# Attention probabilities and o turned in 32 by 32 blocks by VectorE instead of TensorE, and projection slots that hold one Q, one K and one V tile

## The chip, the cores and the metric

One core of a Trainium2 chip runs the whole program in one launch. The metric is the device time of an execution in microseconds, lower is better; the kernel before was timed in 3 runs.

## What is computed

x is 2 x 1024 tokens of 1024 features, in float32. Attention here is *across the 32 heads of one token*, not across tokens: for each token a 32 x 32 score matrix, a threshold, a softmax, and a 32 x 32 product with v.

```python
q = (x @ Wq.T + bq).reshape(B, S, 32, 32)      # k, v likewise
scores = einsum('bshd,bsgd->bshg', q, k) / sqrt(32)
scores = where(scores > 0.001, scores, -inf)
attn   = softmax(scores, axis=-1)
o      = einsum('bshg,bsgd->bshd', attn, v).reshape(B, S, 1024)
x1     = layernorm(x + o @ Wo.T + bo)
g, u   = x1/128 @ w_gate.T, x1/128 @ w_up.T    # 2752 inner features
inter  = trunc(clip(silu(g) * u * 128, -128, 127))
down   = trunc(clip(inter @ w_down.T * 128, -128, 127))
out    = layernorm(x1 + down)
```

## The kernel before

Matmuls of float32 operands are done as three products of fp32r halves: every operand is split into a high part (ScalarE, a cast) and a low part (VectorE, a subtraction). The program has three stages. Each engine has its own instruction order, written out by hand, and the engines meet through counting semaphores; nothing plans the order at run time.

**Projection loop.** The 2048 tokens are four chunks of 512. For each chunk 24 tiles of 128 output features (8 each of Q, K, V) are computed, transposed (features on partitions, tokens along the free dimension). Three slots (`tile_ps0..2`, `w_raw/w_hi/w_lo`) take three tiles per iteration, so 8 iterations make a chunk and 32 the stage. ScalarE adds the bias while it copies a tile out of PSUM into `stage`, and SP stores that to a scratch in DRAM. The weight features are ordered so that row d*32+h is feature d of head h.

**Attention.** When a chunk is stored, SP loads it back in two halves (`load_half`): the chunk is cut into four groups of 128 tokens, group j on partitions 32j to 32j+31, and within it feature d is the partition and (head, token) the free dimension. A batch is 16 tokens from each of the four groups, so 64 tokens ("16 quads"): 8 batches a chunk, 32 in all. Attention runs LAG = 10 iterations behind the projections, one batch (b = it - 10) an iteration. For a batch:

- GpSimd packs q and v token by token (`q_pack`, `v_pack`, L446, L451). ScalarE places k block-diagonally (`k_diag`, four copies, L500).
- TensorE computes the scores of a quad against the block-diagonal k (`scores`, L749). Quad t = 4u + c writes partitions 32c to 32c+31, so that `scores_ps` has on a partition (c, head), and along the free dimension (u, group j, head).
- VectorE runs the softmax (L648 to L662, ScalarE the exponential at L505) and turns v in 32 x 32 blocks into `v_diag` (`place_v`, L641).
- `turn_probs` (L758): TensorE transposes the probabilities in four 128 x 128 blocks into `probs_ps`; ScalarE copies them to `probs_t` (L509).
- `probs_by_v` (L768): the products with v, into `pv_ps`; ScalarE copies them to `o_rows` (L513).
- `turn_o` (L776), one iteration later: TensorE turns the rows back with four transposes into `o_ps`; ScalarE copies them to `o_out` (L521), which SP stores once a chunk (`store_o`).

TensorE's order in an iteration is scores(b), tile 0, `turn_o(b-1)`, tile 1, `turn_probs(b)`, tile 2, `probs_by_v(b)`. ScalarE's is exponential, k placement, then for each slot the stage copy and the split of the next weights, with the three copies named above after slots 0, 1 and 2. VectorE's is softmax and `place_v`, then the low parts of the three weight slots (L631). At a chunk's last iteration x of the next chunk is split on ScalarE and VectorE (L481, L626).

**Tail.** The last ten batches don't fit beside the loop. Batch 22 runs by itself; then eight steps project o to x1 (`project`, L821) one tile of 128 tokens each, with one batch each. Such a step is, on TensorE: scores, three k of the projection, `turn_o(b-1)`, `turn_x1` of the tile before, three k, `turn_probs(b)`, two k, `probs_by_v(b)`. On ScalarE: exponential, k placement, high part of the next tile's o (L576), copy of o, copy of the turned x1, copy of the probabilities, copy of the rows of o, the square root of the norm. On VectorE: softmax and `place_v`, low part of the next o (L690), then bias and residual sum (L702, waits for the projection), statistics and normalization (L705 to L711). TensorE may overwrite `proj_ps` for the next tile when L702 has read it. The last batch stands beside the first tile of the following stage (`start["project"]`, L1025), which takes its first two operands through `split_hi` (ScalarE) and `split_lo` (VectorE); `split_hi` waits until q, k and v of all batches are packed, since their buffers are overlaid.

**The rest** (from 778 us to the end) is projection of the other tiles, gate, up and down products and the final norm. The change doesn't touch it.

## Time and profile before

| what | value |
|---|---|
| device time, 3 runs | median 2146.32 us (2145.72 to 2149.58) |
| profiled execution | span 2140.4 us from first to last instruction (the only time shown of it) |
| median above that span | 5.9 us |
| busy | TensorE 2083.0, VectorE 1019.3, ScalarE 790.8, GpSimd 128.5 us |
| projection loop without attention | up to 174.4 us |
| projection loop with batches 0 to 21 | 174.4 to 602.3 us |
| tail, batches 22 to 30 | 602.3 to 761.4 us |
| last batch beside the next stage | 761.4 to 778.1 us |

PE is TensorE's matmuls, PEld its weight loads, DVE VectorE, ACT ScalarE, POOL GpSimd, SP the engine that issues the DMAs. The chain of waits is followed back from the last instruction: at each point it names what the rest was waiting for. "issue" in it is time in which an engine waited for nothing that the profile shows. A grouped row gives busy time and the mean of one instruction; TensorE's overlap, so their sum is more than the time they take.

### The profile page before, as it was taken

To read this page: it belongs to the slowest core of one execution; us is meant where nothing else is said; L and a number is where in the kernel's file an instruction comes from. 1 tells how busy PE (TensorE), PEld (TensorE's weight loads), DVE (VectorE), ACT (ScalarE), POOL (GpSimd) and SP (SyncE) were. 2 spreads that over 40 slices of the span, in tenths; PEclk is the share of its full clock that TensorE was granted. 3 is DMA by queue.
4 is the path that set the end of the run, shared out by engine and by line. 5 is a ranking of instruction groups with operands and counts; after the bars stand their busy time and mean duration, and the time that the engine had idled before them with its cause. 6 is when DMAs were issued, how large, how long until landed. Compare 5 with 4: busy or idle time off the path is not lost.

```text
span 2140.4 us, 28600 instructions
## 1 busy us (share of the span) xinstructions
PE 2083.0 (97%) x11136; PEld 1711.9 (80%) x11136; DVE 1019.3 (48%) x1247; ACT 790.8 (37%) x876; POOL 128.5 (6%) x86
## 2 busy tenths in 40 slices
PE   8999999999968999999999999999999999999997
PEld 7878888888857878888888888887788888888885
DVE  3234564565456757343434344466434343434546
ACT  3236666666556743222222222222322222222222
POOL 0001111111112222000000000000000000000000
PEclk9999999999989999999999999999999999999998
DMA  6468569468376367211111112513311111113222
GB/s 203 142 195 235 161 171 232 157 182 212 103 218 181 139 199 249 92 49 49 49 49 49 49 49 82 168 68 113 111 49 49 49 49 49 49 49 133 82 68 92
DMA packets 199880, 249.95 MB, mean 117 GB/s; under 512 B 107280, under 2 KB 156560, under 8 KB 196368
## 3 DMA queue, kind: packets, MB, share of 16 engines
q1 hardware_dynamic: 199824, 249.18, 38.2%
q8 instruction: 38, 0.62, 0.1%
q14 instruction: 18, 0.15, 0.0%
HBM read 190.43 MB, written 58.72 MB: 116 GB/s over the span
## 4 chain that ended last, share of the span: by engine, by line
PE 95%; DVE 3%; issue 1%; ACT 1%; DMA 0%; ACTq 0%; POOL 0%; DVEq 0%; POOLq 0%
PE bank L1616 43%; PE tile_ps L737 25%; PE bank L1638 13%; PE bank L1025 4%; PE proj_ps L821 3%; PE bank L1651 2%; PE pv_ps L768 2%; PE scores_ps L749 1%; PE probs_ps L758 1%; PE o_ps L776 1%; DVE wo_lo L717 0%; DVE x_lo L626 0%; PE bank L1592 0%; PE bank L1669 0%; PE turn_ps L832 0%
## 5 line engine op out<-in xcount | busy, mean ns | idle before, releaser
L1616 PE MATMUL bank<-xt_hi,slot_hi 128*128 128x512 f32 x1376 | 424.1, 389 | 1.3 <-DVE slot_lo L1347 0.7
L1616 PE MATMUL bank<-xt_lo,slot_hi 128*128 128x512 f32 x1376 | 423.7, 389 | 0.0
L1616 PE MATMUL bank<-xt_hi,slot_lo 128*128 128x512 f32 x1376 | 423.6, 389 | 0.0
L1347 DVE TENSOR_TENSOR slot_lo<-raw,slot_hi 128x1024 fp32r<-128x1024 f32 (+2 forms) x124 | 162.3, 1309 | 377.8 <-ACT slot_hi L1189 234.0
L737 PE MATMUL tile_ps<-x_hi,w_hi 128*128 128x512 f32 x768 | 307.2, 400 | 9.4 <-DVE x_lo L626 9.2
L1616 PEld LDWEIGHTS bank<-xt_hi,slot_hi 128*128 128x128 f32 x1376 | 257.9, 188 | 55.3 <-issue 1.1
L1616 PEld LDWEIGHTS bank<-xt_hi,slot_lo 128*128 128x128 f32 x1376 | 258.3, 188 | 53.7
L1616 PEld LDWEIGHTS bank<-xt_lo,slot_hi 128*128 128x128 f32 x1376 | 258.3, 188 | 53.7
L737 PE MATMUL tile_ps<-x_hi,w_lo 128*128 128x512 f32 x768 | 300.6, 391 | 0.0
L737 PE MATMUL tile_ps<-x_lo,w_hi 128*128 128x512 f32 x768 | 299.9, 390 | 0.0
L631 DVE TENSOR_TENSOR w_lo<-w_raw,w_hi 128x1024 fp32r<-128x1024 f32 x96 | 122.7, 1278 | 278.6 <-ACT w_hi L488 278.4
L1189 ACT CAST slot_hi<-raw 128x1024 fp32r<-128x1024 f32 x86 | 90.1, 1047 | 353.2 <-PE bank L1616 343.8
L1435 DVE TENSOR_TENSOR val<-bank,silu 128x1024 f32<-128x1024 f32 x42 | 51.4, 1225 | 310.5 <-PE bank L1616 310.5
L1638 PE MATMUL bank<-inner,slot_hi 128*128 128x512 f32 x616 | 191.7, 393 | 0.0
L1638 PE MATMUL bank<-inner,slot_lo 128*128 128x512 f32 x588 | 182.4, 391 | 0.0
L737 PEld LDWEIGHTS tile_ps<-x_hi,w_hi 128*128 128x128 f32 x768 | 144.6, 188 | 43.2 <-DVE w_lo L631 7.5
L737 PEld LDWEIGHTS tile_ps<-x_hi,w_lo 128*128 128x128 f32 x768 | 144.5, 188 | 31.4
L737 PEld LDWEIGHTS tile_ps<-x_lo,w_hi 128*128 128x128 f32 x768 | 144.8, 189 | 28.2
L1246 ACT ACTIVATE silu<-bank 128x1024 f32<-128x1024 f32 (+1 forms) x44 | 45.2, 1028 | 293.6 <-PE bank L1616 293.6
L500 ACT COPY k_diag<-k_in 32x512 f32 (+1 forms) x128 | 141.8, 1108 | 20.4 <-POOL q_pack L446 12.7
L537 ACT ACTIVATE stage<-tile_ps,bias 128x512 f32<-128x512 f32 x96 | 66.1, 689 | 191.3 <-PE tile_ps L737 187.4
L1638 PEld LDWEIGHTS bank<-inner,slot_hi 128*128 128x128 f32 x616 | 115.0, 188 | 24.6
(122 smaller groups left out, 2161.5 us busy)
## 6 DMA issues: line engine op xcount, KB each, us to landing
w_raw<-in_w_qkv SPq DMA_DIRECT2D x96, 512.0 KB, 3.4
raw<-in_w_gu SPq DMA_DIRECT2D x86, 512.0 KB, 3.3
qkv_scratch<-stage SPq DMA_DIRECT2D x96, 256.0 KB, 2.8
raw<-in_w_d SPq DMA_DIRECT2D x32, 704.0 KB, 4.1
q_in<-qkv_scratch SPq DMA_DIRECT2D x32, 256.0 KB, 6.5
k_in<-qkv_scratch SPq DMA_DIRECT2D x32, 256.0 KB, 9.3
v_in<-qkv_scratch SPq DMA_DIRECT2D x32, 256.0 KB, 12.2
o_scratch<-o_out SPq DMA_DIRECT2D x16, 512.0 KB, 7.7
```

What stands on the lines that cost most here:

```text
L500: last = nc.scalar.copy(k_diag[g, :, j, :], k_in[g, half, :, t].rearrange("p a h t -> p t (a h)"))
L537: nc.scalar.activation(stage[s], tile_ps[s][:], ACT.Identity, bias=bias[:, bass.ds(m, 1)]).then_inc(tile_staged[s], 1)
L631: nc.vector.tensor_tensor(w_lo[s][:], w_raw[s][:], w_hi[s][:].bitcast(F32), ALU.subtract).then_inc(w_ready[s], 1)
L737: last = nc.tensor.matmul(tile_ps[s][:], w[s][:, k, :], x[:, k, :], start=(k == 0 and n == 0), stop=(k == KT - 1 and n == 2))
L821: last = nc.tensor.matmul(proj_ps[:, n * 512:(n + 1) * 512], o[u][:, k, :], w[:, k, n * 512:(n + 1) * 512], start=(k == 0 and m == 0), sto ...
L1025: last = nc.tensor.matmul(proj_ps[u][:, n * 512:(n + 1) * 512], o[u][:, k, :], w[:, k, n * 512:(n + 1) * 512], start=(k == 0 and m == 0), ...
L1189: nc.scalar.copy(slot_hi[gate_slot(chunk, u)][:, 0:KT, :], raw[u][:, 0:KT, :]).then_inc(w_hi_ready[u], 1)
L1246: nc.scalar.activation(silu[0:rows, :], gate_ps[chunk][0:rows, :], ACT.Silu, scale=1.0 / 128.0).then_inc(silu_ready, 1)
L1347: return nc.vector.tensor_tensor(dst, src, hi.bitcast(F32), ALU.subtract)
L1435: nc.vector.tensor_tensor(val[r, :], up_ps[r, :], silu[r, :], ALU.mult).then_inc(product, 1)
L1616: last = nc.tensor.matmul(ps[:, h * 512:(h + 1) * 512], w[s][:, k, :], xt[:, k, h * 512:(h + 1) * 512], start=(k == 0 and m == 0), stop=(k ...
L1638: last = nc.tensor.matmul(down_ps[chunk][u][:, half * 512:(half + 1) * 512], w[s][:, c, :], inner[:, h * PIECE + c, half * 512:(half + 1) ...
```

## The change

Quads are numbered anew. A group of 128 tokens is looked at as (half a, column block c, y) with 4 blocks of 16 tokens in a half, and a batch takes 4 consecutive tokens u from each of the 4 blocks c, and not 16 consecutive ones. V is stored with its group index and its block index exchanged (the stage copy of the V slot does it, in two activations). With this, turning each 32 x 32 block of the probabilities in place gives what the product with v needs, and the turned rows of o land where `o_out` wants them. So VectorE's 32 x 32 block transpose replaces TensorE's 128 x 128 ones:

- `turn_probs` and ScalarE's `copy_probs` go. `softmax` ends with a VectorE transpose `probs` to `probs_t` (128x512), ahead of `place_v`.
- `turn_o` moves from TensorE to VectorE (128x512, straight out of `pv_ps` into `o_turn`), and ScalarE's `copy_rows` goes. In the loop it stands behind the low part of slot 0 of the next iteration; in the tail behind `place_v`. `probs_by_v(b)` now waits for `turn_o(b-1)`.
- The copies into `q_pack`, `v_pack`, `k_diag` and `o_out` get permuted patterns with one more dimension. `copy_o` moves behind slot 1, and in the tail behind `take_x1t`.
- `tile_ps` slots: slot 0 takes the Q tiles, slot 1 K, slot 2 V; weight and scratch rows are indexed to match.
- `probs_by_v` keeps its place behind the three tiles; the wait for the identity moves behind the loop.

```diff
+    o_halves = m["o_out"][:].rearrange("p h (a c y) -> p h a c y", a=2, c=4)
+    by_rows = [m[n][:].rearrange("p a h (c y) -> p a h c y", c=4) for n in ("q_in", "k_in")]
+    by_cols = m["v_in"][:].rearrange("p a h (j y) -> p a h j y", j=4)
...
-                row = at(sp, (it - ITERS * chunk) * (SLOTS * P) + s * P)
+                row = at(sp, (it - ITERS * chunk) * P + s * HID)
                 tile = qkv_dram[chunk, :, bass.ds(row, P), :].rearrange("b p t -> p b t")
-                weights = None if load_tile is None else at(sp, load_tile + s)
+                weights = None if load_tile is None else at(sp, load_tile + s * KT)
...
-            t = bass.ds((i - half * (BATCHES // 2)) * QUADS, QUADS)
+            t = bass.ds((i - half * (BATCHES // 2)) * 4, 4)
 
             pool.wait_ge(scores_done, b)
-            nc.gpsimd.tensor_copy(q_pack[:], q_in[:, half, :, t].rearrange("p h t -> p t h")).then_inc(q_packed, 1)
+            nc.gpsimd.tensor_copy(q_pack[:].rearrange("p (u c) h -> p c u h", c=4),
+                                  by_rows[0][:, half, :, :, t].rearrange("p h c u -> p c u h")).then_inc(q_packed, 1)
             if between:
                 between()
 
             pool.wait_ge(v_packed, b)
-            nc.gpsimd.tensor_copy(v_pack[:], v_in[:, half, :, t].rearrange("p h t -> p t h")).then_inc(v_copied, 1)
+            nc.gpsimd.tensor_copy(v_pack[:].rearrange("p (u j) h -> p j u h", j=4),
+                                  by_cols[:, half, :, :, t].rearrange("p h j u -> p j u h")).then_inc(v_copied, 1)
...
+            t = bass.ds((b % (BATCHES // 2)) * 4, 4)
             for j in range(4):
                 g = slice(32 * j, 32 * j + 32)
-                last = nc.scalar.copy(k_diag[g, :, j, :], k_in[g, half, :, t].rearrange("p a h t -> p t (a h)"))
+                last = nc.scalar.copy(k_diag[g, :, j, :].rearrange("p (u c) h -> p c u h", c=4),
+                                      by_rows[1][g, half, :, :, t].rearrange("p a h c u -> p c u (a h)"))
             last.then_inc(k_placed, 1)
...
-        def copy_probs(b):
-            act.wait_ge(probs_turned, b + 1)
-            nc.scalar.copy(probs_t[:], probs_ps[:]).then_inc(probs_copied, 1)
-
-        def copy_rows(b):
-            act.wait_ge(pv_done, b + 1)
-            nc.scalar.copy(o_rows[:], pv_ps[:]).then_inc(pv_copied, 1)
-
         def copy_o(b, first_chunk=False):
             act.wait_ge(o_turned, b + 1)
             if not first_chunk:
 
                 act.wait_ge(o_stored, (b // BATCHES) * 64)
-            t = bass.ds((b % BATCHES) * QUADS, QUADS)
-            nc.scalar.copy(o_out[:, :, t].rearrange("p h t -> p t h"), o_ps[:]).then_inc(o_copied, 1)
+            half = bass.ds(b // (BATCHES // 2) % 2, 1)
+            t = bass.ds((b % (BATCHES // 2)) * 4, 4)
+            nc.scalar.copy(o_halves[:, :, half, :, t].rearrange("p h a c u -> p (a u) c h"),
+                           o_turn[:].rearrange("p (u c) h -> p u c h", c=4)).then_inc(o_copied, 1)
...
-                m = (it - ITERS * chunk) * SLOTS + s
-                nc.scalar.activation(stage[s], tile_ps[s][:], ACT.Identity,
-                                     bias=bias[:, bass.ds(m, 1)]).then_inc(tile_staged[s], 1)
+                n = bass.ds((it - ITERS * chunk) + s * KT, 1)
+                if s < SLOTS - 1:
+                    nc.scalar.activation(stage[s], tile_ps[s][:], ACT.Identity,
+                                         bias=bias[:, n]).then_inc(tile_staged[s], 1)
+                else:
+
+                    for h in range(2):
+                        last = nc.scalar.activation(
+                            stage[s].rearrange("p (c h j y) -> p h j c y", c=4, h=2, j=4)[:, h],
+                            tile_ps[s][:].rearrange("p (j h c y) -> p h j c y", j=4, h=2, c=4)[:, h],
+                            ACT.Identity, bias=bias[:, n])
+                    last.then_inc(tile_staged[s], 1)
                 if split:
                     split_w(s, it + 1)
-                if before and s == 0:
+                if before and s == 1:
                     copy_o(b - 1, not o_used)
-                if att and s == 1:
-                    copy_probs(b)
-                if att and s == 2:
-                    copy_rows(b)
...
-            copy_o(b - 1)
             if not isinstance(t, int) or t > 0:
                 take_x1t(t - 1, 1 - u)
-            copy_probs(b)
+            copy_o(b - 1)
             if last:
                 start["split_hi"](act, 0)
-            copy_rows(b)
...
+        def turn_o(b):
+
+            dve.wait_ge(pv_done, b + 1)
+            dve.wait_ge(o_copied, b)
+            nc.vector.transpose(o_turn[:], pv_ps[:]).then_inc(o_turned, 1)
...
+            dve.wait_ge(softmax_step, step + SOFTMAX_STEPS)
+
+            dve.wait_ge(pv_done, b)
+            nc.vector.transpose(probs_t[:], probs[:]).then_inc(probs_turned, 1)
             place_v(b)
 
-        def iteration(chunk, it, split, att, x_changes):
+        def iteration(chunk, it, split, att, before, x_changes):
             if att:
                 softmax(it - LAG)
-            if split:
-                for s in range(SLOTS):
-                    if x_changes and s == SLOTS - 1:
-                        split_x(chunk + 1)
+            for s in range(SLOTS):
+                if x_changes and s == SLOTS - 1:
+                    split_x(chunk + 1)
+                if split:
                     split_w(s, it + 1)
+                if before and s == 0:
+                    turn_o(it - LAG - 1)
 
         split_w(0, 0)
         split_x(0)
@@ -680,10 +688,14 @@
         for first, count, chunk, new_x, next_x, split, att in SEGMENTS:
             if first == LAG:
                 dve.wait_ge(zeroed, 2)
-            loop(dve, first, count, lambda it: iteration(chunk, it, split, att, next_x), peel=int(first in (0, LAG)))
+                iteration(chunk, first, split, True, False, False)
+                first, count = first + 1, count - 1
+            loop(dve, first, count, lambda it: iteration(chunk, it, split, att, att, next_x),
+                 peel=int(first == 0))
...
             softmax(t + (TAIL + 1))
+            turn_o(t + TAIL)
             if last:
                 start["split_lo"](dve, 0)
             else:
@@ -726,6 +739,8 @@
             norm(t, u)
         tail(dve, step)
         softmax(ATT_BATCHES - 1)
+        for b in (ATT_BATCHES - 2, ATT_BATCHES - 1):
+            turn_o(b)
...
-        def turn_probs(b):
-
-            pe.wait_ge(softmax_step, (b + 1) * SOFTMAX_STEPS)
-            pe.wait_ge(probs_copied, b)
-            for u in range(4):
-                last = nc.tensor.transpose(probs_ps[:, 4 * u:4 * u + 4, :], probs[:, 4 * u:4 * u + 4, :], ident[:])
-            last.then_inc(probs_turned, 1)
-
         def probs_by_v(b):
             pe.wait_ge(v_packed, b + 1)
-            pe.wait_ge(probs_copied, b + 1)
-
-            pe.wait_ge(pv_copied, b)
-            for t in range(QUADS):
-                u, c = divmod(t, 4)
-                last = nc.tensor.matmul(pv_ps[32 * c:32 * c + 32, 4 * u:4 * u + 4, :], probs_t[:, t, :],
-                                        v_diag[:, t, :, :], start=True, stop=True)
+            pe.wait_ge(probs_turned, b + 1)
+
+            pe.wait_ge(o_turned, b)
+            for n in range(QUADS):
+                u, j = divmod(n, 4)
+                last = nc.tensor.matmul(pv_ps[32 * j:32 * j + 32, 4 * u:4 * u + 4, :], probs_t[:, n, :],
+                                        v_diag[:, n, :, :], start=True, stop=True)
             last.then_inc(pv_done, 1)
 
-        def turn_o(b):
-            pe.wait_ge(pv_copied, b + 1)
-            pe.wait_ge(o_copied, b)
-            for u in range(4):
-                last = nc.tensor.transpose(o_ps[:, 4 * u:4 * u + 4, :], o_rows[:, 4 * u:4 * u + 4, :], ident[:])
-            last.then_inc(o_turned, 1)
-
-        def iteration(chunk, it, new_x, att, before):
+        def iteration(chunk, it, new_x, att):
 
             b = it - LAG
             if att:
@@ -786,26 +786,18 @@
 
                 pe.wait_ge(tile_staged[s], it)
                 tile(s, new_x and s == 0, chunk)
-                if before and s == 0:
-                    turn_o(b - 1)
-                if att and s == 1:
-                    turn_probs(b)
-                if att and s == 2:
-                    probs_by_v(b)
+            if att:
+                probs_by_v(b)
...
             project(t, u, range(0, 3), first)
-            turn_o(b - 1)
             if not first:
                 turn_x1(t - 1, 1 - u)
-            project(t, u, range(3, 6), first)
-            turn_probs(b)
-            project(t, u, range(6, KT), first).then_inc(proj_done, 1)
+            project(t, u, range(3, KT), first).then_inc(proj_done, 1)
             probs_by_v(b)
...
         start["project"](pe)
-        turn_o(b - 1)
         turn_x1(FT - 1, 1)
-        turn_probs(b)
         probs_by_v(b)
-        turn_o(b)
```

## Rows read from the trace of the kernel before

**Rows 1.** The page's head and its summary of the chain by engine.

```profile
span 2140.4 us, 28600 instructions
...
PE 95%; DVE 3%; issue 1%; ACT 1%; DMA 0%; ACTq 0%; POOL 0%; DVEq 0%; POOLq 0%
```

**Rows 2.** Chain of waits, one loop iteration (start us, us, what).

```profile
465.81 1.01 PE pv_ps L768 x32
...
467.69 5.67 PE tile_ps L737 x24
...
473.36 0.44 PE o_ps L776 x4
...
479.30 0.44 PE probs_ps L758 x4
...
479.74 5.49 PE tile_ps L737 x24
```

**Rows 3.** Chain of waits, tail, first three steps.

```profile
634.01 8.30 issue
...
642.31 1.94 PE pv_ps L768 x32
...
674.75 7.55 issue
...
685.95 4.67 PE proj_ps L821 x18
```

**Rows 4.** Stretches: busy us (instructions) by engine, granted clock, DMA share, GB/s.

```profile
602.30:690.00 87.70, 60.04 (x529) 49.39 (x530) 52.43 (x73) 51.87 (x59) 20.42 (x13) 0.86 0.86 236
```

**Rows 5.** Chain of waits, first iteration with a batch.

```profile
175.39 11.11 PE tile_ps L737 x48
```

**Rows 6.** Groups by line, forms apart (busy us, mean ns, idle before).

```profile
L758 PE MATMUL probs_ps<-ident,probs 128*128 128x128 f32 x128 | 19.8, 278 | 5.9 <-DVE probs L662 5.9
...
L509 ACT COPY probs_t<-probs_ps 128x512 f32<-128x512 f32 x32 | 19.0, 592 | 0.0
...
L500 ACT COPY k_diag<-k_in 32x512 f32 x88 | 97.7, 1111 | 6.1 <-POOL q_pack L446 5.3
...
L537 ACT ACTIVATE stage<-tile_ps,bias 128x512 f32<-128x512 f32 x96 | 66.1, 689 | 191.3 <-PE tile_ps L737 187.4 <-DMA qkv_scratch<-stage 3.4
```

**Rows 7.** Timeline of VectorE in the iteration of rows 2 (start us, us, instruction, idle before).

```profile
468.74 0.68 DVE L648 TENSOR_REDUCE s_max<-scores_ps 128x16 f32<-128x512 f32 x1
...
473.75 2.85 DVE L641 STREAM_TRANSPOSE v_diag<-v_pack 32x512 f32<-32x512 f32 x4
...
479.89 1.22 DVE L631 TENSOR_TENSOR w_lo<-w_raw,w_hi 128x1024 fp32r<-128x1024 f32 x1 [3.29 <-ACT w_hi L488]
```

**Rows 8.** Timeline of ScalarE in the tail.

```profile
635.51 4.26 ACT L500 COPY k_diag<-k_in 32x512 f32<-32x512 f32 x4 [7.43 <-POOL q_pack L446]
...
641.59 0.63 ACT L509 COPY probs_t<-probs_ps 128x512 f32<-128x512 f32 x1
...
678.88 1.04 ACT L576 CAST first_o_hi<-x 128x1024 fp32r<-128x1024 f32 x1 [8.30 <-DMA x<-o_scratch]
```

**Rows 9.** Timeline of VectorE in the tail.

```profile
681.10 1.22 DVE L702 TENSOR_TENSOR y_tok<-proj_ps,x_tok 128x1024 f32<-128x1024 f32 x1
...
711.06 2.08 DVE L690 TENSOR_TENSOR first_o_lo<-x,first_o_hi 128x1024 fp32r<-128x1024 f32 x1 [0.26 <-ACT first_o_hi L576]
...
714.42 1.22 DVE L702 TENSOR_TENSOR y_tok<-proj_ps,x_tok 128x1024 f32<-128x1024 f32 x1 [1.29 <-PE proj_ps L821]
...
743.99 1.23 DVE L702 TENSOR_TENSOR y_tok<-proj_ps,x_tok 128x1024 f32<-128x1024 f32 x1 [1.05 <-PE proj_ps L821]
```

**Rows 10.** Chain of waits, end of the tail and last batch.

```profile
761.38 11.28 PE bank L1025 x48
...
778.10 11.00 PE bank L1025 x48
```

**Rows 11.** Timeline of VectorE, softmax of the last batch.

```profile
769.50 0.69 DVE L662 TENSOR_TENSOR probs<-s_keep,s_inv 128x512 f32<-128x512 f32 x1
```

More of the change, by code:

```diff
@@ L174, in memory @@
         sb(attention, "v_diag", [P, QUADS, 4, HD])
-        for name in ("q_pack", "v_pack", "s_shift", "s_exp", "s_keep", "probs", "probs_t", "o_rows"):
+        for name in ("q_pack", "v_pack", "s_shift", "s_exp", "s_keep", "probs", "probs_t", "o_turn"):
             sb(attention, name, [P, QUADS, HEADS])
@@ L369, in sync @@
             for n in range(2):
-                iteration(chunk, first + ITERS - 2 + n, None if last else n * SLOTS)
+                iteration(chunk, first + ITERS - 2 + n, None if last else n)
         for s in range(SLOTS):
@@ L617, in scalar @@
         take_x1t(FT - 1, 1)
-        copy_probs(b)
-        copy_rows(b)
         copy_o(b)
@@ L788, in iteration @@
                 tile(s, new_x and s == 0, chunk)
-                if before and s == 0:
-                    turn_o(b - 1)
-                if att and s == 1:
-                    turn_probs(b)
-                if att and s == 2:
-                    probs_by_v(b)
+            if att:
+                probs_by_v(b)
         for first, count, chunk, new_x, next_x, split, att in SEGMENTS:
-            if first == LAG:
-                pe.wait_ge(bias_in, 48)
-            if new_x or first == LAG:
-                iteration(chunk, first, new_x, att, att and first > LAG)
+            if first == LAG or new_x:
+                iteration(chunk, first, new_x, att)
                 first, count = first + 1, count - 1
-            loop(pe, first, count, lambda it: iteration(chunk, it, False, att, att),
-                 peel=int(first == LAG + 1))
+            loop(pe, first, count, lambda it: iteration(chunk, it, False, att), peel=int(first == LAG + 1))
+        pe.wait_ge(bias_in, 48)
         scores(TAIL, TAIL * SOFTMAX_STEPS)
-        turn_o(TAIL - 1)
-        turn_probs(TAIL)
         probs_by_v(TAIL)
```

26 lines of the change are left out of this document (10 added, 16 removed).

## Prediction, made before the changed kernel ran

> **What bounds the kernel now.** I read the page's summary of the chain of work that ended last first: it runs through TensorE (PE) for 95% of the 2140.4 us span [rows 1]. So an instruction taken off TensorE is worth its place in the queue, and work that is given to VectorE or ScalarE costs something only where TensorE ends up waiting. That has to be read stage by stage, and three stages hold attention batches: 22 iterations of the projection loop (174 to 602 us, batches 0 to 21), a tail of a bare batch and eight output-projection steps (602 to 761 us, batches 22 to 30), and the last batch beside the first tiles of the next stage (761 to 778 us).
>
> In the projection loop the chain of waits is TensorE alone: a batch's products with v (1.01 us), scores, a tile, four turns of o in 0.44, a tile, four turns of probabilities in 0.44, a tile [rows 2]. Nothing but TensorE is in it apart from the two chunk changes, where x is split. In the tail it isn't so: "issue" stalls of 8.30 and 7.55 us stand ahead of the products with v [rows 3], and the clock granted over 602 to 690 us is 0.86 of full [rows 4]. The products behind a stall take 1.94 us instead of 1.01, i.e. TensorE at its lower level (1.2 instead of 2.4 GHz) right after standing still [rows 2, 3].
>
> **What the turns cost TensorE.** One group of four turns takes 0.44 us of the chain. The tile behind it takes 5.49, while a tile directly behind a tile takes 11.11 - 5.67 = 5.44 [rows 2, 5]. So a group is worth 0.44 + 0.05 = 0.49 or a little more, and an iteration 0.99. 21 iterations have both groups and the first one has only the turn of probabilities: 21 x 0.99 + 0.49 = 21.3 us. I put no loss against it in the matmuls with v: their number, shapes and 32-column placement stay, only the order in which quads go to quadrants changes, and they were behind the last tile already.
>
> A trap lies in the grouped rows: each turn of probabilities shows 278 ns busy [rows 6], 1.1 us for a group. But TensorE's instructions overlap, and the chain advances 0.11 us for each. The Trainium skill (TensorE: Matmul & The Clock Gate, Part 4: PE-mode transpose) states about 275 ns for one 128x128 transpose inside a kernel; the busy rows agree with that, the chain doesn't charge it. By that figure the loop alone would give 43 groups x 1.1 = 47 us; I go by the chain.
>
> **What is added.** VectorE turns 128x512 f32 twice for each batch (probabilities out of SBUF, o out of PSUM). The trace has no such form. The nearest row is its turn of v, four of 32x512 in 2.85 us (0.71 each), which together cover 128 partitions [rows 7]. Lower end 0.69 us (partitions side by side, as s_max over 128x512, [rows 7]), upper end 2.85 (one quadrant after the other). I take 0.70: the reduction takes on 128 partitions what the turn takes on 32. The second one reads PSUM; s_max reads the scores from PSUM in 0.68 [rows 7], so no surcharge.
>
> The Trainium skill (VectorE: DVE Perf Modes, The three transpose paths) gives 311 ns for 128x128 in bf16 on VectorE. Four of those blocks would be an estimated 1.24 us for 128x512; in the tail that would add about 1.1 us a step on top of what follows, some 5 us in all. No row here shows a 128-partition turn, and I stay with 0.70.
>
> ScalarE loses two copies of 0.59 us per batch [rows 6]. It gets the V tile in two 128x256 activations instead of one 128x512; between half and all of the present 0.69 each, so 0 to 0.7 us more [rows 6]. Net it has less to do. Its k placement (4 x 1.11 us, [rows 6]) and the o copy get a third free dimension with the same inner stride (64 and 128 elements), and so do GpSimd's two copies, which lie off the chain in the loop. The bounds: unchanged, or once more the step that separates a straight copy from a strided one (0.59 against 1.11, [rows 6]), about 1.6 for each copy. I take unchanged, since the inner step is what differs between those two. SP issues the same DMAs with the same sizes in the same order, to other rows of the scratch and from other weight tiles; 0.
>
> **Does the loop hide it?** Per batch the new waits are: products with v wait for the turned probabilities, for v, and for the turn of the previous o. The last one is queued on VectorE behind softmax, the v turns and w_lo of slot 0, which waits in its turn for ScalarE's k placement. In the worst iteration, where the k placement came late, w_lo starts at 479.89 and ends at 481.1 [rows 7]; plus 0.7 for the first turn if it is pushed along, plus 0.7 for the second: 482.5. The products with v are due when the third tile ends, 485.23 now and 484.2 with the turns gone [rows 2]. It holds with 1.7 us to spare. Queued behind that turn are w_lo of slots 1 and 2, needed an iteration later. So the loop stage keeps its whole 21.3 us. At the chunk changes TensorE waits for x, which hangs on the last tile's end, and that moves with it.
>
> **The tail.** The 8.30 us stall isn't TensorE's: ScalarE stood 7.43 us for GpSimd's q_pack (a load), then placed k, split o, copied o, and came to the copy of the probabilities only at 641.59 [rows 3, 8]. With VectorE turning them that dependence is gone, and so it is at 674.75, where the copy stood behind a split of o that waited 8.30 us for its load [rows 8]. What is late next is the load itself: the output projection of that tile needs o split on both engines, and the sum of the tile before it (VectorE, 681.10 to 682.3) [rows 9]. TensorE began it at 685.95 [rows 3]; now it can at 682.3. That is 3.65 us. The load is issued after the store of an earlier o, which comes an estimated 0.9 us earlier (the normalization no longer waits for the table load behind the copy of the rows of o). Against this, TensorE has now stood still right ahead of the projection, so the lower clock falls on it and not on products with v and scores: -1.7 us (half of the 3.6 us from 642.31 to the projection's start, [rows 3]). And two groups fewer until the end of that step: +0.97. Together 3.8. The gain at the first stall doesn't add: both loads come when they come.
>
> From there on steps are 14.8 us (714.42 to 743.99 is two), bound by TensorE with little room: VectorE waits 1.29 and 1.05 us for the projection, and is in its own work or its own waits for the other 13.75 [rows 9]. It gets 1.44 (two turns with gaps), and the split of o, which takes 2.08 us beside GpSimd's v_pack [rows 9] against 1.22 for the same form alone (w_lo, [rows 7]), gets back an estimated 0.4, because the turn of o now stands beside v_pack; 0.25 of idle ahead of that split goes. 13.75 + 1.44 - 0.4 - 0.25 = 14.55, while TensorE needs 14.8 - 0.99, so about 13.8. So the bound passes to VectorE, and of the 0.99 of a step only 0.25 is kept: three steps, 0.8 us.
>
> In the last step the chain leads over VectorE's v turns, GpSimd, ScalarE, VectorE's split and sum to the next stage's first matmul [rows 10]. The turn of probabilities stands ahead of the v turns: -0.7. The turn of o lies beside GpSimd. After that, between 761.38 and 778.10 [rows 10] three groups (1.3 us) and a copy go from TensorE's chain, but VectorE must now do the turn of the last o before it splits the next stage's second tile, and that waits for the last products with v. Counted from 761.34: probabilities 8.9 (770.2, [rows 11]), turned 9.6, v turned 12.4, o turned 13.1, products 14.2, last o turned 14.95, split 16.2, against 16.7 now: 0.5 won.
>
> Tail in all: 3.8 + 0.8 - 0.7 + 0.5 = 4.4. Everything behind is bound by TensorE (matmuls of L1616 and on) and not touched.
>
> **Sum.** 21.3 + 4.4 = 25.7 us off the profiled execution's span of 2140.4, so 2114.7. The median of the runs is 5.9 above that span (2146.32), which I take for what lies around the span and the spread of executions; so I forecast 2120.6, rounded 2120.5.
>
> **Rivals.**
> A. The tail gives everything back, and some of the loop (VectorE's turns 1.2 to 1.8 us, or slowed beside GpSimd as the split is, or strided copies dearer). At 1.3 us each a tail step is 15.7, and three steps (1.2 each), the one before them (0.5), the last (0.6) and the end (1.2) lose 6 us; at 1.8 it is twice that: 2126 to 2132. For it: VectorE has 1 us of room there [rows 9]. Against: its 128x512 rows take 0.69. 9 in 100, half of it still inside my range.
> B. Slower: the turns go quadrant by quadrant, 2.85 us each. In the loop this is just hidden. In the tail VectorE's step grows to 13.75 - 0.25 + 5.7 = 19.2 us: 4.4 more in each of three steps, 1 in the stalled one, 4 ahead of it through a later store and load of o, 3 in the last and 4 at the end, 25 in all against 21.3 won in the loop: 2150. It decides from about 2.6 us per turn. 4 in 100: only the fourfold v turn speaks for it, and that is four instructions.
> C. It does more than I count: the clock doesn't fall ahead of the projection, and the first stall's gain is kept since the loads start from earlier events (4 to 8 us more): 2112 to 2116. For it: both stalls are ScalarE's order. Against: the load was the late one. 9 in 100.
> D. Turns cost TensorE their busy time (1.1 us a group, 64 groups): 70 us less, 2076. The chain contradicts it: 1 in 100.
> The forecast itself, 77 in 100, with 2116 to 2125 as its own bounds.
>
> **Numbers.** The likeliest is 2120.5. The range takes in most of A and C: 2113 to 2128. A difference under 0.2% (4.3 us) can't be told from none. Faster by more than that 93 in 100, within it 3 (A at its far end or B with a smaller price), slower 4 (B).
>
> **What would show it.** Right, if the loop's chain of waits has no turn in it and an iteration takes 18.5 us (now 19.5); if VectorE's new transposes take 0.70; if the issue stalls at 634 and 675 are gone, with TensorE waiting for a split of o or the sum instead; and if tail steps are about 14.55 with TensorE waiting for VectorE. Wrong, if products with v in the loop wait for the turn of o, if a 128x512 turn takes over 1 us, or if ScalarE's or GpSimd's permuted copies have grown.

## The result and the profile after

| | before | after |
|---|---|---|
| device time, median | 2146.02 us (2143.33 to 2149.58) | 2119.84 us (2116.81 to 2121.57) |
| ratio to before | | 0.9882 [0.9868, 0.9897] |
| profiled execution: time, span | -, 2140.4 us | 2119.98, 2118.2 us |
| loop, first scores to last stage copy | 174.31 to 602.32 = 428.0 us | 175.51 to 584.40 = 408.9 us |
| from the last stage copy to the eighth sum of the tail (start to start) | 157.8 us | 153.0 us |
| from the last stage copy to the end of the next stage's second tile | 186.8 us | 182.4 us |

The change wins 26 us, 1.2%; 2120.5 was forecast. When both kernels were timed again side by side (2120.18 against 2144.9, ratio 0.9886 [0.9869, 0.9902]), it was 24.7 us. The two profiled executions differ by 22.2 us: 19.1 in the loop and 4.35 behind it, less 1.2 that the new one's execution lost ahead of the first batch, where no changed instruction runs (TensorE's first matmul at the full clock starts at 13.5 us, at 10.7 in the trace of before, and between 10.9 and 13.9 in the others).

The page's head, its busy times and its summary of the chain by engine:

```profile
span 2118.2 us, 28132 instructions
...
PE 2057.7 (97%) x10880; PEld 1689.9 (80%) x10880; DVE 1062.0 (50%) x1311; ACT 767.2 (36%) x844; POOL 134.0 (6%) x86
...
PE 87%; DVE 4%; SPq 4%; DMA 2%; issue 1%; ACT 1%; ACTq 0%; DVEq 0%
```

TensorE's share of the chain fell from 95 to 87% [rows 1]. What took it over stands in the tail: up to the third sum SP's queue and the loads of o behind it, from the fourth sum on VectorE. The chain of waits over a loop iteration (start us, us, what), which answers to [rows 2]:

```profile
454.99 0.44 PE pv_ps L775 x16
455.43 0.87 PE scores_ps L764 x32
456.30 16.55 PE tile_ps L752 x72
472.85 1.01 PE pv_ps L775 x32
473.86 1.10 PE scores_ps L764 x32
474.96 16.54 PE tile_ps L752 x72
```

Three tiles stand together and no turn is among them. From one batch's products with v to the next is 18.66 us (491.51 - 472.85) where I forecast 18.5. Now the grouped rows, forms apart (busy us, mean ns | idle before), which answer to [rows 6] and [rows 7]:

```profile
L637 DVE STREAM_TRANSPOSE v_diag<-v_pack 32x512 f32<-32x512 f32 x128 | 88.6, 692 | 1.3
...
L670 DVE STREAM_TRANSPOSE probs_t<-probs 128x512 f32<-128x512 f32 x32 | 22.8, 711 | 1.1
L644 DVE STREAM_TRANSPOSE o_turn<-pv_ps 128x512 f32<-128x512 f32 x32 | 22.7, 710 | 1.6 <-PE pv_ps L775 1.3
...
L540 ACT ACTIVATE stage<-tile_ps,bias 128x256 f32<-128x256 f32 x64 | 26.7, 469 | 62.9 <-PE tile_ps L752 62.9
...
L502 ACT COPY k_diag<-k_in 32x512 f32 x88 | 98.3, 1118 | 8.0 <-POOL q_pack L446 7.2
```

The term on which the sign hung is settled by two of them: 128x512 is turned in 0.71 us, out of SBUF and out of PSUM alike, and 32x512 in 0.69, so at this free length 128 partitions cost what 32 do. The k placement with its extra dimension takes 1.118 (1.111 before), and two half activations of the V slot come to 0.94 for 0.69 before.

But TensorE waits in places that the prediction passed over. Its waits (us in total, times, longest):

```profile
PE pv_ps L775 <- DVE o_turn L644: 14.2, 3, 9.0
PE proj_ps L813 <- DVE y_tok L714: 9.5, 4, 6.2
...
PE scores_ps L764 <- issue: 4.8, 1, 4.8
```

Two of the three waits for the turn of o (8.98 and 3.38 us) belong to the tail's first batches. There the first stall of [rows 3] has not gone but split up: 3.38 us ahead of the products with v, 4.84 ahead of the next scores, which start at 622.22, when ScalarE's placement of k has ended. As before the change, that placement was late because GpSimd's `q_pack` waited for a load:

```profile
617.88 4.25 ACT L502 COPY k_diag<-k_in 32x512 f32<-32x512 f32 x4 [8.41 <-POOL q_pack L446]
```

and 2.53 ahead of the next projection. The bare batch's products with v begin 10.8 us behind the last stage copy, for 9.7 before, and the first sum of the tail comes 1.2 us later than before.

The third wait is in the loop, in the iteration where SP stores a chunk of o. ScalarE's timeline there, and then VectorE's and TensorE's in one view each:

```profile
356.89 0.69 ACT L535 ACTIVATE stage<-tile_ps,bias 128x512 f32<-128x512 f32 x1 [6.00 <-DMA qkv_scratch<-stage]
358.49 1.05 ACT L490 CAST w_hi<-w_raw 128x1024 fp32r<-128x1024 f32 x1 [0.90 <-DMA w_raw<-in_w_qkv]
```

```profile
359.57 1.23 DVE L627 TENSOR_TENSOR w_lo<-w_raw,w_hi 128x1024 fp32r<-128x1024 f32 x1 [7.15 <-ACT w_hi L490]
360.71 0.71 DVE L644 STREAM_TRANSPOSE o_turn<-pv_ps 128x512 f32<-128x512 f32 x1
```

```profile
361.56 1.08 PE L775 MATMUL pv_ps<-v_diag,probs_t 128*32 128x128 f32 x32 [1.80 <-DVE o_turn L644]
```

SP spent 5.99 us on issuing that store, so the store of a stage tile and the next weights behind it in its queue came late. The wait passes from ScalarE's stage copy over the high part and the low part of the weights to the turn of o, which only stands behind them, and on to the products with v: 1.80 us.

The kernel before has the same store, but it did not stand at the same place. SP's timeline before, then after:

```profile
341.91 6.54 SPq L350 DMA_DIRECT2D o_scratch<-o_out  x4
```

```profile
341.70 5.99 SPq L350 DMA_DIRECT2D o_scratch<-o_out  x4
```

The next iteration's scores start at 349.34 before and at 342.15 after. So the store began 7.4 us ahead of that iteration before, and 0.45 us ahead of it in the new kernel. SP issues it when the last copy of o of the chunk has ended (341.88 and 341.67), and the change moved `copy_o` from behind slot 0 to behind slot 1. Before, the first stage copy of that iteration waited for no store (357.90), and its w_lo started 11.1 us behind the scores (360.48); now it starts 17.4 us behind them (359.57). No run put `copy_o` back to its old place, so that this is the whole of it isn't shown.

### The profile page after: what moved, and what is told of

Read it like the earlier page. It is cut to its first block, busy times and chain, and to the rows that moved or that the text cites. A ratio compares the mean times of both kernels' runs of the same rounds, so it can differ in the third digit from the quotient of the medians.

```text
span 2118.2 us, 28132 instructions
## 1 busy us (share of the span) xinstructions
PE 2057.7 (97%) x10880; PEld 1689.9 (80%) x10880; DVE 1062.0 (50%) x1311; ACT 767.2 (36%) x844; POOL 134.0 (6%) x86
## 4 chain that ended last, share of the span: by engine, by line
PE 87%; DVE 4%; SPq 4%; DMA 2%; issue 1%; ACT 1%; ACTq 0%; DVEq 0%
PE bank L1602 44%; PE tile_ps L752 22%; PE bank L1624 13%; PE bank L1011 4%; PE bank L1637 2%; DMA x<-o_scratch 1%; SPq L324 1%; PE pv_ps L775 1%; PE scores_ps L764 1%; SPq L341 1%; PE proj_ps L813 1%; DVE v_diag L637 1%; SPq L350 1%; SPq L389 1%; DMA w_raw<-in_w_qkv 1%
## 5 line engine op out<-in xcount | busy, mean ns | idle before, releaser
L1624 PE MATMUL bank<-inner,slot_lo 128*128 128x512 f32 x588 | 182.4, 391 | 0.0
L502 ACT COPY k_diag<-k_in 32x512 f32 (+1 forms) x128 | 142.6, 1114 | 23.5 <-POOL q_pack L446 15.6
L1624 PEld LDWEIGHTS bank<-inner,slot_lo 128*128 128x128 f32 x588 | 110.4, 188 | 24.2
```

Of the source, the lines that this page charges most:

```text
L502: last = nc.scalar.copy(k_diag[g, :, j, :].rearrange("p (u c) h -> p c u h", c=4), by_rows[1][g, half, :, :, t].rearrange("p a h c u -> p ...
L1624: last = nc.tensor.matmul(down_ps[chunk][u][:, half * 512:(half + 1) * 512], w[s][:, c, :], inner[:, h * PIECE + c, half * 512:(half + 1) ...
```

## Experiments

Two theories. **By place** (mine): a turn is worth what TensorE's queue advances over it, 0.49 us a group, and what VectorE got costs only where VectorE leads. The **rivals** of it: the groups' busy time counts (1.1 us a group), or the tail carries the gain (one of its two stalls was gone, the other split up), or something else that the change brought does it (V halves, order of quads, copies).

**1. TensorE's turns put back in the loop of the new kernel**, as matmuls whose result is unused (the edit in short, as all that follow):

```diff
 # e1, TensorE's loop iteration, behind tiles 0 and 1
+    if att and s < 2:      # not behind tile 0 of the first batch
+        for u in range(4):
+            nc.tensor.transpose(idle_ps[:, 4*u:4*u+4, :], ident[:], ident[:])
```

> The changed kernel, with TensorE doing as many 128x128 turns in the loop as before (43 groups of four, of the identity into a bank that nobody reads); VectorE's turns stay. Theory, that the loop's gain is the turns' place in TensorE's queue (0.49 us a group): 21 us slower than the changed kernel, about 2141, and tiles behind a group 5.49 instead of 5.44 us. Rival, that the gain came from the waits on ScalarE's copies that went with the turns: these stay gone, so under 5 us slower, about 2120 to 2125. Rival, that a turn costs its busy time (1.1 us a group): 47 us slower, about 2167.

Measured: 2139.56 us (2136.73 to 2141.26, 10 runs), ratio to before 0.9979 [0.9969, 0.9989]. The chain of waits of one iteration:

```profile
467.36 5.67 PE tile_ps L753 x24
473.02 0.44 PE idle_ps L792 x4
473.46 5.50 PE tile_ps L753 x24
...
479.39 5.47 PE tile_ps L753 x24
484.87 1.01 PE pv_ps L776 x32
```

This is the pattern of [rows 2] again, and it costs 19.7 us against after's median: 43 groups, 0.46 us each. The loops of the two traces give 0.47: the turns take 15.2 us from start to start, and the tiles 5.2 more than in after. So nearly the whole gain is the place in TensorE's queue; with it given back, 4.2 us are left against before, timed beside it at 2143.78 (2.4 to 6.6 by the interval), which is the tail's share and agrees with the traces' 4.35. The busy-time rival would have asked for 47 us. On the Trainium skill's figure (TensorE: Matmul & The Clock Gate, Part 4: PE-mode transpose, about 275 ns for one transpose): the busy time of one agrees with it [rows 6], and the place in the queue that this run measures is 0.11.

**2. The tail alone**: the kernel before, with VectorE's turns in batches 22 to 31 only. Its quads keep their old numbers, so o is not right for these batches; the work is the same.

```diff
 # e2: before, but in the tail
+    softmax ends with  dve.transpose(probs_t, probs)
+    dve.transpose(o_rows, pv_ps)          # turn_o
-    tensor turn_probs, turn_o;  scalar copy_probs, copy_rows
```

> The kernel before, with only batches 22 to 31 turned by VectorE (the numbering of quads is the old one, so o and what follows is not right for those batches). Theory, that loop and tail add up (loop 19 to 21, tail and end 4.4 us): 4 to 5 us faster than before, about 2141.5, with both stalls ahead of the products with v gone. Rival, that the tail only gives back what the loop won (VectorE as the new bound): no faster than before, 2146 or slower.

Measured: 2141.59 us (2140.02 to 2145.46), ratio 0.9991 [0.9982, 1.0001]: 2.2 us, not told from none by its interval. The trace says why it is less than 4: up to the eighth sum it is 3.93 us ahead of before; then both of its first next-stage tiles began at TensorE's lower level (granted clock 0.87 over each). The chain:

```profile
759.51 12.86 PE bank L1024 x48
...
776.40 12.83 PE bank L1024 x48
```

Before they took 11.28 and 11.00 [rows 10]. Its loop was also 1.3 us longer than before's in that execution, ahead of the first edited batch. So the tail alone wins about 4 and can lose half of it to the clock at its end. Experiment 1 and this one give the tail from two sides: 4.2 and 2.2, the second with an interval from none to 3.9.

**3. Both of VectorE's turns doubled** in the new kernel (the first of each pair signals a semaphore of its own and is waited for).

> The changed kernel, with each of VectorE's two new turns done twice in a row. Theory, that VectorE bounds the tail from the fourth step on and nothing else depends on it: 1.5 us more in each of three steps, 1.5 in the last, 1.5 to 2 at the end and up to 1.5 at a stalled step, so 8 to 9 us slower than the changed kernel, about 2128.5, of which the loop gives at most 1.5 (one iteration, where the products with v already waited 1.80 us for the turn of o). Rival, that TensorE still bounds everywhere and VectorE's turns are free: within 2 us, 2118 to 2122. Rival, that the turns also cost in every iteration of the loop: over 30 us slower.

Measured: 2134.42 us (2129.94 to 2136.55), ratio 0.9955 [0.9939, 0.9972]; 14.6 us more than after. The trace puts 2.6 in the loop, 9.5 up to the eighth sum and 3.2 behind it. TensorE's waits:

```profile
PE pv_ps L780 <- DVE o_turn L647: 30.3, 12, 10.5
```

In the loop the extra 1.4 us an iteration stay hidden but for four iterations. In the tail they don't: steps of 15.6 us instead of 14.4, and one of 17.69 and one of 19.63. Those two are each 2 us longer than the doubling explains, which is most of what the run has above the 8 to 9 expected. They hold something I hadn't counted, in VectorE's timeline of the first:

```profile
699.97 0.16 DVE L726 RECIPROCAL rstd<-root 128x1 f32<-128x1 f32 x1 [0.36 <-ACT root L610]
700.17 2.93 DVE L728 TENSOR_SCALAR y_tok<-y_tok,moments,rstd 128x1024 f32<-128x1024 f32 x1
```

The normalization takes 0.81 us in most steps and 2.93 here, where GpSimd's x + bias began at 700.15, 0.02 us ahead of it, and lasted 2.40. In after's own trace the normalization at 681.47 came first: it took 0.81, and GpSimd's, from 681.67, took 2.87 instead of 2.4. Whichever starts first keeps the way; which of them it is changes with the execution, of the plain new kernel too. In the trace of after again GpSimd's began at 678.89, and the normalization was the late one:

```profile
678.96 2.88 DVE L723 TENSOR_SCALAR y_tok<-y_tok,moments,rstd 128x1024 f32<-128x1024 f32 x1
```

That step took 16.44 us instead of 14.4. So doubling a cost on an engine that leads can add more than the cost, and this run doesn't size the turns: it shows that VectorE leads the tail. (The Trainium skill, GPSIMD Engine Reference, Specifications: GpSimd shares its SBUF interfaces with VectorE, for some VectorE instructions. These rows agree; the turns of o show none of it: in after 15 of the 32 stand beside a GpSimd instruction, and none took over 0.76.)

**4. The turn of o ahead of softmax in the loop**, against the 1.80 us stall.

```diff
 # e4, VectorE's loop iteration
+    if before: turn_o(it - LAG - 1)
     softmax(it - LAG)
     split_w(0, it + 1)
-    if before: turn_o(it - LAG - 1)
```

> The changed kernel, with the turn of the previous o ahead of the softmax in the loop and not behind the low part of slot 0 (tail unchanged). Theory, that the 1.80 us stall of the products with v at 361.6 us comes from the turn's place behind a late weight load: that stall goes, 1 to 2 us faster than the changed kernel, about 2118.3. Rival, that products with v then wait for something else that is as late (v turns pushed back by 0.7 us, or the slot's weights for the next tile): same time, and the wait shows at the next tile.

Measured: 2118.74 us (2117.40 to 2119.45), ratio 0.9886 [0.9869, 0.9902]. The wait is gone from its trace and the loop takes 406.7 us, 21.3 less than before; but by the medians it can't be told from after. The two later versions with this move (v1, v2) show no such wait either; of the six traces with the turn in its old place and all else as after in the loop (after, after again, e5 to e8), five show one.

**5 to 7. Three places behind the loop**, each an edit of the new kernel.

```diff
 # e5, VectorE, last batch
-    turn_o(30); turn_o(31); ...; start["split_lo"](dve, 1)
+    turn_o(30); start["split_lo"](dve, 1); turn_o(31)
 # e6, SP: the load of o for the third tile goes ahead of the
 # last half chunk's load
+    load_o(2, 0)
     load_half(CHUNKS - 1, 1)
 # e7, TensorE, fourth projection of the tail
+    24 matmuls 128x512 into idle_ps, ahead of its waits
```

> The changed kernel, with the low part of the next stage's second tile (slot_lo, VectorE) ahead of the turn of the last batch's o and not behind it. Theory, that the end of the tail lost 1 us where I forecast 0.5 won because that split stood behind a turn that waits for the last products with v: TensorE's 2.13 us wait at 752 us goes, 2.0 us faster than the changed kernel, and 3.5 if the 48 matmuls behind it then also take 11.3 and not 12.8 us (granted clock); 2116 to 2118. Rival, that the wait's end only moves to another operand of that tile: same time as the changed kernel.

> The changed kernel, with the load of o for the third tile of the tail issued ahead of the twelve loads of the last half chunk, not behind them. Theory, that loads and not TensorE or VectorE set the first three tail steps: the wait of 3.1 us for that load goes, the store of o and the load behind it come about 4 us earlier, and the third sum (77.6 us behind the loop's end) comes 2 to 4 us earlier: 2116 to 2118. Rival, that VectorE's chain sets them (its idle ahead of the split is 1.9 us there): under 0.5 us faster. Rival, that the postponed loads delay the batch that needs them: slower.

> The changed kernel, with 24 matmuls that nobody reads on TensorE in the gap ahead of the fourth tail projection (TensorE's eight tail steps are also written out instead of looped). Theory, that the gap costs twice, once by itself and once because the projection behind it starts at the lower granted clock: its first 18 matmuls take 4.4 instead of 7.03 us, and the sum behind it comes 1.6 us earlier (then VectorE sets it): about 2118. Rival, that those 18 are slow for another reason (operands, PSUM): still 7 us, and the time doesn't move.

| edit | median us | ratio to before | less than after's 2119.84 |
|---|---|---|---|
| e5 | 2116.20 (2113.41 to 2118.56) | 0.9868 [0.9852, 0.9885] | 3.6 |
| e6 | 2118.90 (2115.60 to 2121.31) | 0.9885 [0.9868, 0.9901] | 0.9 |
| e7 | 2119.50 (2118.15 to 2119.66) | 0.9882 [0.9866, 0.9899] | 0.3 |

The kernels were timed at different times, and before's own median moved between 2143.8 and 2146.0 from one to the next; by the ratios to it, which take that out, e5 is 3 us below after and e6 and e7 are level with it. e5 is worth having. From the next stage's first matmul to the end of its second tile it takes 26.1 us, against 28.1 in after's trace and 29.7 in that of after's second timing, where the first tile was as slow as in e5's (12.9): no gap stands ahead of the second tile now, and that tile takes 11.3 instead of 12.8. e7 did what it should and won next to nothing. TensorE over the fourth projection, in after (busy us (instructions), granted clock, DMA share, GB/s):

```profile
663.10:678.00 14.90, 14.15 (x48) 0.80 0.46 162
```

and with the idle matmuls ahead of it:

```profile
663.40:675.30 11.90, 11.15 (x48) 8.86 (x48) 1.00 0.48 155
```

It got the full clock and was 3.0 us shorter, but the sum of the tile came only 0.7 us sooner (92.96 us behind the loop's end for 93.64), since VectorE was in its own work until then. The eighth sum keeps these 0.7; the median doesn't show them beyond its interval. In e6's trace the third tile's sum is 2.5 us earlier (75.0 for 77.6), which the traced end keeps but the median doesn't show beyond its interval. The later versions with this load ahead (v1, v2) speak for it: the eighth sum starts 148.8 to 149.5 us behind the last stage copy in all three traces, and 151.6 to 155.9 in the seven others of the new kernel without doubled turns. What it is worth in time stays open.

**8. A gap filled, and the pieces together.** Between the scores of the last batch and the next stage's first tile TensorE stands still for 1.98 to 2.03 us in eight traces. Behind it the first tile took 11.3 us in three (after, e1, e7) and 12.8 to 12.9 in five (e4, e5, e6, v1, after again). In e3 the gap was 1.05 us and the tile took 11.3, in e2 2.35 and 12.9. To see whether the clock there can be held, e8 is e5 with 8 idle matmuls in the gap. v1 is e4 + e5 + e6; v2 is v1 + e7 + the filled gap. The kernel after ran again beside them.

> The changed kernel with slot_lo ahead of the last turn (as in the run of that alone), and eight matmuls that nobody reads on TensorE in the 2.0 us gap ahead of the next stage's first tile. Theory, that this gap lets the granted clock fall in some executions (that tile took 11.1 us in four traces and 12.7 in five, behind the same 2.0 us of idle): with the gap filled it takes 11.1 to 11.3 us, and 0.5 to 1.6 us are won against slot_lo ahead alone: 2114.6 to 2115.7. Rival, that the 1.6 us come from elsewhere (memory, weight loads): still 12.7 in this trace, no gain, or 0.5 us lost to the added matmuls.

> The changed kernel with three of these moves together: turn of o ahead of the softmax in the loop, slot_lo ahead of the last turn, load of o ahead of the half chunk. Theory, that they act in different places and add up (1.1 by the run of the first alone, 2 to 3.5, 2 to 4): 5 to 8 us faster than the changed kernel, 2112 to 2115. Rival, that what is won in the tail is lost again to VectorE's order: no faster than the best of the three alone, about 2117.

> All moves together: turn of o first, slot_lo ahead, load of o ahead, both gaps of TensorE filled. Theory: 1 to 2.5 us faster than the three moves together (2114.7), so 2112.2 to 2113.7. Rival, that VectorE bounds the tail and takes the clock's gain: same as the three together.

> The changed kernel once more, beside the other two. By the spread so far 2117 to 2122, and its gain on the kernel before 24 to 26 us. If the loop's stall at the store of o (1.80 us) is an accident of one trace, it is absent here; if it is built in, it stands again in the iteration around 345 to 363 us.

| kernel | median us | ratio to before |
|---|---|---|
| after again | 2120.18 (2119.78 to 2121.03) | 0.9886 [0.9869, 0.9902] |
| e8 | 2114.76 (2114.02 to 2116.63) | 0.9863 [0.9847, 0.9880] |
| v1 | 2114.73 (2112.84 to 2116.02) | 0.9864 [0.9847, 0.9880] |
| v2 | 2112.70 (2110.99 to 2113.59) | 0.9851 [0.9835, 0.9868] |

In both traces with the gap filled (e8, v2) the clock held. TensorE's timeline in e8, where after's has a gap of 2.00 us:

```profile
733.96 2.11 PE L848 MATMUL idle_ps<-wo_hi 128*128 128x512 f32 x8
736.05 0.73 PE L1017 MATMUL bank<-wo_hi,slot_hi 128*128 128x512 f32 x2
...
747.17 1.03 PE L828 MATMUL turn_ps<-ident,y_tok 128*128 128x128 f32 x8
```

The first tile is through in 11.3 us (the next instruction starts at 747.17), and the second in 11.26. From the first matmul to the end of the second tile it is 25.4 us, 0.7 less than in e5: of the 1.6 won in the first tile the rest went into a wait of 0.87 us ahead of the second. Three of eight traces had the full clock without the filling, so two of two make it likely rather than certain; for the second tile the rows are plainer. Behind its gap of 2.13 or 2.14 us the clock fell in all seven traces that have it, and behind 0.09 or 0.87 us (e5, v1, e8, v2) in none. After's own second timing lost both, in its chain:

```profile
738.22 12.86 PE bank L1011 x48
...
755.10 12.83 PE bank L1011 x48
```

v2 is the best version, 7.1 to 7.5 us below after and 32 below before: its longest run (2113.59) lies under the shortest of after (2116.81). Its head:

```profile
span 2110.2 us, 28193 instructions
```

The single edits sum to 5.6 us (e4, e5, e6) and v1 has 5.1. How v2's further 2.0 divides between the two fillings wasn't tried.

## Why the prediction came out as it did

- **A group of four turns is 0.49 us.** Right: 0.46 to 0.47 by experiment 1, where busy time would be 1.1. The loop's term of 21.3 was 19.1 in the first trace, 20.3 in the second, and 21.3 with the turn of o ahead of softmax. What lacked in the first is the wait of the next point but one, 1.8, and scores that take up to 1.10 us in the chain for 0.87 to 0.94, 0.6 over the stage; why they do stays open.
- **VectorE's 128x512 turn is 0.70.** Right (0.71), taken from the row of the same form and not from the like-named one [rows 7]. The estimate from the Trainium skill (VectorE: DVE Perf Modes, The three transpose paths) was 1.24; the measurement decides. ScalarE's V slot costs 0.25 more, inside 0 to 0.7. ScalarE's permuted copies are nearly unchanged (k 1.118 for 1.111, o 1.147 for 1.093 in the loop). GpSimd's copy of v took 1.37 in the loop's mean for 1.11, which is one of the prediction's own signs of being wrong, but it is off the chain; what made it longer wasn't tried.
- **"The loop hides it, with 1.7 us to spare in the worst iteration."** This step failed. I had taken the iteration with the latest k placement as the worst. Worse is the one with the store of o, where SP's queue makes w_lo late by another way. The prediction put SP's part at 0, since it issues the same DMAs in the same order; it left out that the store waits for `copy_o`, which the change moved, and that it so began 0.45 us ahead of the iteration and not 7.4. Products with v that wait for the turn of o in the loop stand in the prediction as a sign of being wrong, and they came, in one iteration of 22 in after's trace. It costs 0 to 2.1 us in an execution (the waits for the turn of o in the loop: 1.8 in after, 0.7, 1.1, 2.1 and 0.4 in after again, e5, e7 and e8, none in e1 and e6).
- **The fourth projection 3.8 us earlier.** Right in mechanism for this step: the 7.55 us stall of [rows 3] is gone, TensorE waits for the sum (6.16 us) and then projects at its lower clock (0.80). Of the 8.30 us stall ahead of it this isn't so (3.38 and 4.84 us are left of it, see above), but the forecast counted nothing on that one. ScalarE's timeline shows the load as the late one, as said:

```profile
639.03 1.05 ACT L578 CAST first_o_hi<-x 128x1024 fp32r<-128x1024 f32 x1 [3.12 <-DMA x<-o_scratch]
...
659.73 1.04 ACT L578 CAST first_o_hi<-x 128x1024 fp32r<-128x1024 f32 x1 [7.81 <-DMA x<-o_scratch]
```

  The third sum came 1.2 us earlier (0.9 estimated), the fourth 3.3. The clock term of -1.7 was too large: the full clock is worth 3.0 us of TensorE's time there but 0.7 of the sum's (e7), since VectorE was the next bound already in that step. By the forecast's other terms the sum at full clock would come 5.5 us earlier than before; in e7's trace it comes 4.0 earlier.
- **Steps of 14.55, bound by VectorE.** Right in this trace: 14.45, 14.41, 14.45, for 15.12, 14.70, 14.87 before; after again and e1 have 16.4 and 16.5 for the first of them, by the normalization beside GpSimd, which the forecast has only in its rival A. That is 1.4 kept in three steps, for 0.8. I had set before's steps at 14.8 from two of them [rows 9]. VectorE's chain through one of them, in its own work all the way from the turns of v to the sum (the 0.77 of "issue" lies inside the split of o, which runs for 1.56 us from 705.41):

```profile
702.49 0.70 DVE v_diag L637
703.21 0.70 DVE v_diag L637
704.66 0.72 DVE o_turn L644
705.41 0.72 DVE first_o_lo L702
706.13 0.77 issue
706.90 1.22 DVE y_tok L714
```

- **The last step, -0.7.** It lost nothing (16.09 us for 16.12). Before's own trace had an operation of the probabilities at 1.67 instead of 0.69 beside GpSimd there, so without that the step would have been about 15.1 before, and the new one 1.0 dearer: the error in the forecast is larger than the trace shows.
- **The end, +0.5.** It came out as -0.4, in two parts that I had not separated. TensorE began the second tile 6.2 us earlier than before, counted from the loop's end, 1.4 more than the eighth sum. Then the tile began at the lower level behind a gap:

```profile
754.01 12.82 PE bank L1011 x48
```

  for 11.00 in [rows 10]: 1.8 given back. I had counted the turn of the last o as a delay of 0.7 and not as a gap that the clock would answer.
- **Sum and offset.** The tail's 4.4 was 4.35, but by a 3.3, a 1.4, a 0.0 and a -0.4 for a 3.8, a 0.8, a -0.7 and a 0.5. The offset of 5.9 was not what lies around the span: after's profiled execution took 2119.98 for a span of 2118.2, so that is 1.8. The other 4.1 is where before's profiled execution stood among its own runs (2141.4 to 2149.6 over all its runs; later medians 2143.8 to 2144.9). The gain by traces is 22.2, by medians 24.7 to 26.2, against a forecast of 25.7. That the time was met within a microsecond is in part luck: by the traces the sum of 25.7 was 23.4 (19.1 and 4.35), so the mechanism and its size hold to about 2 us, not better.
- **Rivals.** B and D fell with the 0.71 and with experiment 1. A (the tail gives back) needed dearer turns or a slowing beside GpSimd; the second came in the normalization, in some executions, at 2 us a time. Experiment 3 shows its mechanism at work at twice the price: 9.5 us in the tail alone. C did not come: the clock fell ahead of the projection, if at little cost, and no first stall's gain came through, since the loads set the pace.

## What to carry to other kernels

Charge a TensorE instruction by what the chain advances over it, and an instruction given to another engine by where it is queued: look at every iteration that differs (a store, a chunk change), not only at the one in which the engine in question looked latest, and at what a moved instruction releases: with the copy of o moved by one slot, a store of 6 us began 7 us later against the next iteration. When the bound passes from TensorE to another engine, new short gaps come up in TensorE, and behind them it may run at its lower clock. Moving what TensorE waits for ahead of what it doesn't, and filling the other gap with idle matmuls, won 5.4 us more here (e8 against after, timed side by side). And one profiled span set against a median of other executions can be 4 us off in a kernel with a spread of 8.

## What the runs showed of the hardware

- A VectorE 32x32 block turn in f32 takes 0.69 us for 32x512 and 0.71 for 128x512, out of SBUF (0.711) and out of PSUM (0.710) alike.
- VectorE's normalization (128x1024, one tensor input) beside a GpSimd addition of 2.40 us took 2.93 instead of 0.81 where GpSimd began first; where VectorE began first, GpSimd's took 2.87.
- TensorE's clock behind the same gap of 2.0 us, in the same kernel, stayed full in one execution and fell in another: 11.3 us (granted clock 1.00) against 12.9 (0.87) for 48 matmuls. With the gap filled it was full in both traces. Why it goes one way or the other stays open.
- SP spent 5.99 us on issuing the four DMAs of one store of o (6.54 in the kernel before), and what stood behind them in its queue waited.
